# Squares alternate between partition halves, and ScalarE casts phi in a nonlocal block

**Profiler page.** How to read it: one execution, slowest core, us unless ns; L and a number is a source line. 1 busy time by engine, 2 the same in 40 slices (tenths; PEclk the granted TensorE clock), 3 DMA queues, 4 the chain that set the end, 5 groups by cost and what they waited for, 6 DMA issues and landing times.

```text
span 1304.2 us, 23089 instructions
## 1 busy us (share of the span) xinstructions
PE 1246.4 (96%) x7344; PEld 1201.6 (92%) x7344; DVE 1094.6 (84%) x2314; ACT 908.2 (70%) x2024; POOL 806.1 (62%) x616
## 2 busy tenths in 40 slices
PE   7799999999999999999999999999999999999996
PEld 7699999999989998999999999899998999998995
DVE  6788888878988899788888988889888888888894
ACT  4477667767767676777776767677676767677674
POOL 2267575676666766566666666567674775745454
PEclk9899999999999999999999999999999999999999
DMA  4657758766487755975569567586676776666755
GB/s 149 197 158 206 206 158 224 195 205 189 139 246 211 204 153 156 273 206 160 170 178 280 166 171 195 174 245 178 179 209 178 213 196 182 203 197 176 188 137 142
DMA packets 169238, 247.53 MB, mean 190 GB/s; under 512 B 26784, under 2 KB 107680, under 8 KB 169120
## 3 DMA queue, kind: packets, MB, share of 16 engines
q1 hardware_dynamic: 141536, 205.61, 57.0%
q10 hardware_dynamic: 27584, 40.46, 10.0%
HBM read 76.09 MB, written 56.62 MB: 102 GB/s over the span
## 4 chain that ended last, share of the span: by engine, by line
PE 56%; DVE 17%; SPq 8%; POOL 6%; DMA 5%; ACT 4%; issue 4%; ACTq 0%
PE ps_s L486 9%; PE ps_s L488 9%; PE ps_s L487 9%; DVE quads L862 8%; PE ps_y L486 7%; PE ps_y L488 6%; PE ps_y L487 6%; DVE prob L829 6%; SPq L312 4%; PE ps_s L494 4%; DMA xc<-x 4%; POOL pt_lo L463 3%; PE ps_t L612 2%; SPq L303 2%; ACT prob L686 2%
## 5 line engine op out<-in xcount | busy, mean ns | idle before, releaser
L463 POOL TENSOR_TENSOR pt_lo<-prob,pt_hi 128x512 fp32r<-128x512 f32 x432 | 558.9, 1297 | 326.4 <-ACT pt_hi L768 325.8
L829 DVE TENSOR_SCALAR_CACHE_REDUCE prob<-ps_s 128x768 f32<-128x768 f32 x432 | 406.5, 948 | 93.0 <-PE ps_s L488 54.1
L686 ACT ACTIVATE prob<-prob,neg_max 128x768 f32<-128x768 f32 x432 | 401.8, 930 | 37.2 <-DVE neg_max L835 34.6
L486 PE MATMUL ps_y<-pt_hi,g 128*128 128x384 f32 x864 | 326.3, 378 | 28.4 <-POOL pt_lo L463 13.8
L768 ACT ACTIVATE pt_hi<-prob 128x512 fp32r<-128x512 f32 x432 | 271.9, 629 | 115.4 <-DMA prob<-quads 90.8
L486 PE MATMUL ps_s<-phi_hi,th_hi 128*128 128x384 f32 x864 | 301.0, 348 | 13.0 <-DVE prob L829 11.7
L488 PE MATMUL ps_y<-pt_hi,g 128*128 128x384 f32 x864 | 295.2, 342 | 0.0
L487 PE MATMUL ps_y<-pt_lo,g 128*128 128x384 f32 x864 | 294.9, 341 | 0.0
L487 PE MATMUL ps_s<-phi_lo,th_hi 128*128 128x384 f32 x864 | 292.2, 338 | 0.0
L488 PE MATMUL ps_s<-phi_hi,th_lo 128*128 128x384 f32 x864 | 291.7, 338 | 0.0
L862 DVE STREAM_TRANSPOSE quads<-prob 128x768 f32<-128x768 f32 x288 | 268.8, 958 | 0.4 <-ACT prob L686 0.4
(11 more groups left out here) (93 smaller groups left out, 1527.2 us busy)
## 6 DMA issues: line engine op xcount, KB each, us to landing
prob<-quads SPq DMA_DIRECT2D x384, 144.0 KB, 3.2
prob<-quads SPq DMA_DIRECT2D x480, 72.0 KB, 2.1
prob<-quads ACTq DMA_DIRECT2D x288, 72.0 KB, 3.2
xc<-x SPq DMA_DIRECT2D x48, 384.0 KB, 6.2
g_rows<-g_stage SPq DMA_DIRECT2D x48, 384.0 KB, 4.2
g<-g_rows SPq DMA_DIRECT2D x48, 384.0 KB, 7.5
p_rows<-late SPq DMA_DIRECT2D x48, 384.0 KB, 4.7
prob<-p_rows SPq DMA_DIRECT2D x192, 96.0 KB, 2.5
```

The lines of the kernel that those rows point to most:

```text
L463: nc.gpsimd.tensor_tensor(ring_moved(pt_lo, k), moved_pair(s, k), ring_moved(pt_hi, k).bitcast(F32), ALU.subtract).then_inc(lo0_ready, 1)
L486: nc.tensor.matmul(dst, w_pair[0], x_pair[0], start=begin, stop=False)
L686: nc.scalar.activation(prob[:, s % 2, q, cols], prob[:, s % 2, q, cols], ACT.Exp, bias=neg_max[:, s % 2, q:q + 1], accum_out=part_sum[:, s ...
L829: nc.vector.tensor_scalar(prob[:, s % 2, q, part * 2 * UNIT:(part + 1) * 2 * UNIT].rearrange("p (u c) -> p u c", u=2), ps_s[:, at:at + 2, ...
```

**Starting point.**

| what | before |
|---|---|
| time, median of 3 runs | 1306.75 us (1305.19 to 1306.97) |
| the profiled execution: its time, its span | 1306.0 us, 1304.2 us |
| TensorE busy | 1246.4 us (96%) |
| VectorE busy | 1094.6 us (84%) |
| ScalarE busy | 908.2 us (70%) |
| GpSimd busy | 806.1 us (62%) |
| DMA queue of SyncE, of ScalarE | 57.0%, 10.0% of the 16 engines' span |
| joint square, issue to landing (SyncE, 384 of them) | 144 KB, median 3.2 us |
| single square (SyncE 480, ScalarE 288) | 72 KB, median 2.1 and 3.2 us |
| load of a part of g (48) | 384 KB, median 7.5 us |

**Task.**

```python
x_theta = conv1x1(x, w1, b1).reshape(B, -1, 128)      # x: (8, 256, 48, 48)
x_phi = conv1x1(x, w2, b2).reshape(B, 128, -1)
x_g = conv1x1(x, w3, b3).reshape(B, -1, 128)
att = softmax(einsum('bnc,bcm->bnm', x_theta, x_phi), axis=-1)   # 2304 x 2304 per image
y = einsum('bnm,bmc->bnc', att, x_g).reshape(B, 128, 48, 48)
return x + conv1x1(y, w4, b4)
```

**Patch.** The eight single squares of a step (`ALONE`) were all those from source quads 0 and 1; they are now those from quads 0 and 2, in an order in which neighbours differ in the half of the partitions of both source and destination. The eight joint ones come from quads 1 and 3 in the same manner. At the end of an image the load of the first part of the next g is issued behind the joint squares and the two single ones after them; it was ahead of them. Before the first step one joint square and the two late single ones go to ScalarE's queue. From the second image on, ScalarE instead of VectorE casts phi to its high part; the rest of chunk 4 is taken at tick 17 with that of chunk 5.

```diff
...
     T_SUM, T_YT, T_TURN, T_HI, T_LO, T_OUT, T_STORE = 2, LAG, 8, 9, 10, (T_PROJ + 1, T_PROJ + 4), 1
     PHI_AT = {8: (0,), 10: (1,), 12: (2,), 14: (3,), 16: (4,), 17: (5,)}
+    assert all(t > UNITS + c for t in PHI_AT for c in PHI_AT[t])
+    PHI_LO_AT = {8: (0,), 10: (1,), 12: (2,), 14: (3,), 17: (4, 5)}
     HALF = STEPS // 2
...
     LATE_PAIR = LATE_BLOCK // PAIR
     LATE_SPAN = 16
     TURN_AT = {4 + q * PARTS + k: (q, k) for q in range(MOVED) for k in range(PARTS)}
-    ALONE = 2
-    MOVES = (QUADS + ALONE) * QUADS
+    ALONE = [(0, 0), (2, 2), (0, 1), (2, 3), (0, 2), (2, 0), (0, 3), (2, 1)]
+    JOINT = [(r + 1, (b + 1) % QUADS) for r, b in ALONE]
+    assert sorted(ALONE + JOINT) == [(r, b) for r in range(QUADS) for b in range(QUADS)]
+    MOVES = MOVED * len(ALONE) + len(JOINT)
     X_AT = (3, 5)
-    LATE = [(0, 0), (0, 1)]
-    MOVE_AT = {max(TURN_AT) + 3 + i: [divmod(i + 2, QUADS)] for i in range(6)}
-    assert sum(MOVE_AT.values(), LATE) == [(r, b) for r in range(ALONE) for b in range(QUADS)] and max(MOVE_AT) < BLOCKS
+    LATE = ALONE[:2]
+    MOVE_AT = {max(TURN_AT) + 3 + i: [ALONE[i + 2]] for i in range(6)}
+    assert sum(MOVE_AT.values(), LATE) == ALONE and max(MOVE_AT) < BLOCKS
     FIRST_PROJ = [(c, part) for c in range(STEPS)
                   for part in ((0, 1, 2) if c == 0 else (1, 0, 2) if c < STEPS - 1 else (1, 2, 0))]
...
             return tensor[:, k % RING, MOVED, :, :, :].rearrange("p r j a -> p j r a")
+        def square(s, blocks, r, b):
+
+            return (prob[b * QUAD:(b + 1) * QUAD, s % 2, blocks, r * BLOCKS * QUAD:(r + 1) * BLOCKS * QUAD],
+                    quads[r * QUAD:(r + 1) * QUAD, blocks, b, :, :].rearrange("p q t a -> p q (t a)"))
+
         def late_pair(s, k):
             at = PAIR * (k - LATE_PAIR) * QUAD
...
             def move_first(steps_before, s):
                 sp.wait_ge(span_turned, MOVED * PARTS * steps_before + PARTS)
-                for r in range(ALONE):
-                    for b in range(QUADS):
-                        sp.dma_start(prob[b * QUAD:(b + 1) * QUAD, s % 2, 0, r * BLOCKS * QUAD:(r + 1) * BLOCKS * QUAD],
-                                     quads[r * QUAD:(r + 1) * QUAD, 0, b, :, :].rearrange("p t a -> p (t a)")
-                                     ).then_inc(block_moved, 16)
-
-            def move_both(steps_before, s):
+                for r, b in ALONE:
+                    into, source = square(s, slice(0, 1), r, b)
+                    sp.dma_start(into, source).then_inc(block_moved, 16)
+
+            def move_both(steps_before, s, joint=JOINT, alone=LATE):
                 sp.wait_ge(span_turned, MOVED * PARTS * (steps_before + 1))
-                for r in range(ALONE, QUADS):
-                    for b in range(QUADS):
-                        sp.dma_start(prob[b * QUAD:(b + 1) * QUAD, s % 2, 0:MOVED, r * BLOCKS * QUAD:(r + 1) * BLOCKS * QUAD],
-                                     quads[r * QUAD:(r + 1) * QUAD, :, b, :, :].rearrange("p q t a -> p q (t a)")
-                                     ).then_inc(block_moved, 16)
-                for r, b in LATE:
-                    sp.dma_start(prob[b * QUAD:(b + 1) * QUAD, s % 2, MOVED - 1, r * BLOCKS * QUAD:(r + 1) * BLOCKS * QUAD],
-                                 quads[r * QUAD:(r + 1) * QUAD, MOVED - 1, b, :, :].rearrange("p t a -> p (t a)")
-                                 ).then_inc(block_moved, 16)
+                for r, b in joint:
+                    into, source = square(s, slice(0, MOVED), r, b)
+                    sp.dma_start(into, source).then_inc(block_moved, 16)
+                for r, b in alone:
+                    into, source = square(s, slice(MOVED - 1, MOVED), r, b)
+                    sp.dma_start(into, source).then_inc(block_moved, 16)
             def send_late(steps_before):
...
             for part in range(GPARTS):
                 load_g(0, part, first=True)
             move_first(0, 0)
-            move_both(0, 0)
+            move_both(0, 0, joint=JOINT[:-1], alone=())
             send_late(0)
             def step(n, s, first=False, last=False):
...
                 fetch_late(STEPS * n + s, s)
                 if has_next(s, last):
                     move_first(STEPS * n + s + 1, (s + 1) % STEPS)
+                    move_both(STEPS * n + s + 1, (s + 1) % STEPS)
                     if s == STEPS - 1:
                         load_g(n + 1, 0)
-                    move_both(STEPS * n + s + 1, (s + 1) % STEPS)
-                    if s == STEPS - 1:
                         load_g(n + 1, 1)
                 load_res(n, s, row)
                 for c, _t in proj_chunks(s, last):
...
                     if s == SPLIT_STEP + 1 and t == LATE_THETA and not last:
                         rest_of_theta(n + 1, STEPS - 1)
                     if s == SPLIT_STEP and not last:
-                        for c in PHI_AT.get(t, ()):
+                        for c in PHI_LO_AT.get(t, ()):
                             rest_of_phi(n + 1, c)
...
                     nc.scalar.activation(g_stage[:, c % 2, :, 0, :], src.rearrange("p (b m) -> p b m", m=MID), ACT.Identity,
                                          bias=b3c[:, 0:1]).then_inc(g_rounded, 1)
+            def round_phi(n, c, dubs_before):
+
+                cols = slice(c * COLS, (c + 1) * COLS)
+                act.wait_ge(phi_staged, STEPS * n + c + 1)
+                act.wait_ge(scores_ready, dubs_before + (GROUP - 1) * DUBS + c // 2 + 1)
+                nc.scalar.activation(phi_hi[:, cols], phi[:, cols], ACT.Copy).then_inc(phi_rounded if c < HALF else phi2_rounded, 1)
+
             def exponentials(blocks_before, s, q, part):
                 if part == EXP_ORDER[q][0]:
...
                 if (r, b) == MOVE_AT[min(MOVE_AT)][0]:
                     act.wait_ge(span_turned, MOVED * PARTS * (steps_before + 1))
-                act.dma_start(prob[b * QUAD:(b + 1) * QUAD, s % 2, MOVED - 1, r * BLOCKS * QUAD:(r + 1) * BLOCKS * QUAD],
-                              quads[r * QUAD:(r + 1) * QUAD, MOVED - 1, b, :, :].rearrange("p t a -> p (t a)")
-                              ).then_inc(block_moved, 16)
+                into, source = square(s, slice(MOVED - 1, MOVED), r, b)
+                act.dma_start(into, source).then_inc(block_moved, 16)
             def out_half(k):
...
             for q in range(GROUP):
                 for part in EXP_ORDER[q]:
                     exponentials(0, 0, q, part)
-            for r, b in sum(MOVE_AT.values(), []):
+            act.wait_ge(span_turned, MOVED * PARTS)
+            into, source = square(0, slice(0, MOVED), *JOINT[-1])
+            act.dma_start(into, source).then_inc(block_moved, 16)
+            for r, b in sum(MOVE_AT.values(), LATE):
                 move_square(0, 0, r, b)
             def step(n, s, first=False, last=False):
...
                     if t in MOVE_AT and has_next(s, last):
                         for r, b in MOVE_AT[t]:
                             move_square(g_step + 1, (s + 1) % STEPS, r, b)
+                    if s == SPLIT_STEP and not last:
+                        for c in PHI_AT.get(t, ()):
+                            round_phi(n + 1, c, STEP_DUBS * (g_step + 1))
                     if t == T_STORE and g_step >= 2:
                         store(*divmod(g_step - 2, STEPS))
                     for c, at in proj:
...
                                                scalar=b3c[:, 0:1], in1=g_stage[:, c % 2, :, 0, :].bitcast(F32),
                                                op0=ALU.add, op1=ALU.subtract).then_inc(g_staged, 1)
-            def split_phi(n, c):
+            def split_phi(c):
                 cols = slice(c * COLS, (c + 1) * COLS)
-                dve.wait_ge(phi_staged, STEPS * n + c + 1)
+                dve.wait_ge(phi_staged, c + 1)
                 nc.vector.tensor_copy(phi_hi[:, cols], phi[:, cols]).then_inc(phi_rounded if c < HALF else phi2_rounded, 1)
-                if n == 0 and c < HALF:
-                    dve.wait_ge(phi_rounded, HALF * n + c + 1)
+                if c < HALF:
+                    dve.wait_ge(phi_rounded, c + 1)
                     nc.vector.tensor_tensor(phi_lo[:, cols], phi[:, cols], phi_hi[:, cols].bitcast(F32),
                                             ALU.subtract).then_inc(phi_ready, 1)
...
             for c in range(STEPS):
                 if c == 0:
                     theta_chunk(0, c, prologue=True)
-                    split_phi(0, c)
+                    split_phi(c)
                 else:
-                    split_phi(0, c)
+                    split_phi(c)
                     if c < STEPS - 1:
                         theta_chunk(0, c, prologue=True)
                     if c % 2 == 0:
...
                             theta_chunk(n + 1, c)
                         if t == at + 3:
                             rest_of_g(n + 1, c)
-                    if s == SPLIT_STEP and not last:
-                        for c in PHI_AT.get(t, ()):
```

(1 more changed line is left out.)

**Effect.** New time over old: 0.9965, so close to no change.

| | before | after |
|---|---|---|
| median of 20 runs each | 1307.96 us (1303.65 to 1310.84) | 1303.59 us (1297.63 to 1307.14) |
| ratio, 95% interval | | 0.9965 [0.9955, 0.9975] |
| span of the profiled execution | 1304.2 us | 1300.9 us |
| VectorE, ScalarE busy | 1094.6, 908.2 us | 1080.6, 925.4 us |
| TensorE, GpSimd busy | 1246.4, 806.1 us | 1251.7, 802.4 us |

The kernel is faster by 0.35%: 4.4 us by the medians, 4.6 us by the ratio. Busy time moved from VectorE (14.0 us less) to ScalarE (17.2 us more). The cast of a chunk of phi takes 516 ns (median) on ScalarE and took 352 ns on VectorE; 42 of them moved, six in each of seven split steps, where VectorE's averaged 492 ns and ScalarE's average 520 ns.

What follows compares the result with a forecast made beforehand. The prediction took TensorE, busy 96% of the span, as the bound. Cast 3.5, prologue 1.2 and squares 1.5, less 1.5 us for ScalarE's casts, gave 4.7 us less: 1302 us, range 1294 to 1310 us.

Steps and rivals of the forecast that it cites:

- The cast: Split step: with phi's cast on ScalarE, which already feeds GpSimd, about 0.5 us less per image, 3.5 us in all.
- The 1.5 us taken off: On ScalarE: its casts of phi stand ahead of its own roundings, a loss of 1.5 us subtracted from the savings.
- A saving that runs through to the end: Split steps: about 0.5 us saved in each was counted in full towards the total time, 7 x 0.5 = 3.5 us.
- Prologue: Before the first step: three issues go from SyncE to ScalarE's queue, 0.605 us each; some 1.2 us come off.
- Squares: Square transfers and image border: ScalarE's 90.8 us wait may shrink by a quarter, mostly hidden by TensorE; about 1.5 us.
- The rival: Image borders: g's first part about 6 us later, TensorE waits 1.5 us at each of seven, 1312 us; slower: 0.22.

**Why the prediction came out right, and which of its steps did not.**

**The total.** Forecast was 4.7 us less, 1302 us; measured are 4.4 us less, 1303.59 us, within the range of 1294 to 1310 us. That range holds the time before, 1307.96 us, as well. It is partly luck that the total was met to within 2 us: the saving of the cast was put too low, a loss that was taken off did not show, and one that nobody had counted took its place.

**What carries the gain.** The main cause is that ScalarE casts phi: with nothing else changed, the stretch around each split step (the step of an image in which phi is split) falls from 27.81 to 27.17 us, in all seven images, 4.5 us in all. But it doesn't reach the end by itself: with the cast alone the kernel took 1307.32 us, by the ratio only about 1.0 us less than before (0.9992, interval 0.9977 to 1.0006). With squares, g and prologue changed and the cast left on VectorE it took 1306.0 us (0.9987, 0.9977 to 0.9997). Both together give 0.9965, so taking the cast out of the changed kernel costs about 2.9 us of its 4.6 (by the two intervals about 1 to 5 us).

**The cast, forecast at 0.5 us per image and 3.5 us.** The mechanism was right, the size a little low: it is 0.64 us in the split stretch. The forecast had GpSimd's queue as the reason: the rest of the probabilities stands there behind phi's rest, which waits for the cast. TensorE's wait for it fell from 1.01 to 0.26 us in the fifth image's split step. When VectorE was given six casts of the same size for nobody, the stretch took 27.44 us: 0.37 of the 0.64 us come from GpSimd no longer waiting for VectorE's turn, 0.27 from VectorE's own freed time. Those casts took half as long again as the ones they stood for (30.6 against 20.7 us in all), so the second share is rather too high.

**The 1.5 us taken off for ScalarE's casts ahead of its own roundings.** This term did not show as a loss. The delay is there: counted from the copy of y, ScalarE's rounding behind the first cast was finished 0.41 us later than before (9.02 against 8.61 us). But GpSimd still stood at phi's rest then, so TensorE didn't wait for it, and the 0.64 us are what remains with all six casts on ScalarE.

**A saving that runs through to the end: the step that failed.** The forecast added the savings of the split steps up as if each reached the end. With the cast alone about 1.0 of 4.5 us did. At the image border the shortened step met the load of a chunk of x, 384 KB just ahead of four parts of g in the queue, which GpSimd needs at tick 3 of step 0. Counted from the copy of y that opens the split step, GpSimd got that chunk after 55.3 us before and after 55.3 us with the cast alone (means of six images, single ones 53.9 to 56.4), although the split step was 0.64 us shorter. With the cast alone the seven steps behind the border took 182.8 us instead of 178.1. With that chunk loaded in the split step of the image before they took 174.4, and the cast was worth 4.6 us (1307.09 to 1302.49 us, on a chip where the kernel before took 1309.77) instead of 1.0. The gap of 3.6 us is just larger than its uncertainty of about 3.3, so the load of x is the likely place of the loss and not one shown beyond doubt. Why more of the cast's saving gets through in the changed kernel, whose chunk is loaded at the border as before, stays open. A hint is that GpSimd got it there after 55.0 us with the cast and 55.6 us without, in single profiles.

**Prologue, 1.2 us.** The working doesn't give that number: three issues at 0.605 us are 1.8 us, and ScalarE's queue already carried six squares there. The first copy of y came 0.85 us earlier (83.49 to 82.64 us). But kernels with the old prologue show 82.56 to 83.80 and those with the new one 81.79 to 83.06, so its size is uncertain.

**Squares, 1.5 us, with a quarter off ScalarE's wait.** The wait fell from 90.8 to 70.5 us, 22%. What that is worth was not separated from the prologue: squares, g and prologue are together worth 1.7 us without the cast. The squares' landing hardly changed (3.2 to 3.1 us median).

**The rival, g issued late and TensorE waiting 1.5 us at each border.** Its cost did not reach the time, and the trace after has no wait of TensorE that is put down to a load of g. With g's first part put back ahead of the joint squares the kernel took 1303.88 us (0.9968 against 0.9965). In the profiles the late g makes the steps behind the border 6.9 us longer and the last steps 7.5 us shorter, so the sum stays.

**What to carry to other kernels.**

A wait costs everything that stands behind it in the same queue: look for an instruction whose operand another, busier engine makes, and let the engine make it that feeds the queue anyway. A saving in one stage counts only as far as the next arrival that doesn't move with it, here probably a load at an image border, so follow it with a mark that occurs once a step, and look for the stretch that grows by what another lost. Two changes that are each worth little alone can be worth more together when one shortens a stage and the other clears the place where its gain was lost: here the cast alone was worth 1.0 us, the early load of x alone 3.0 us, and both 7.9 us, by ratios whose intervals are about 2 us to each side.

**What the runs showed of the hardware.**

A cast of 128 x 384 fp32 to fp32r took 516 ns on ScalarE (median; 507 to 549) and 352 ns on VectorE. VectorE's time went with what GpSimd did. In the seven split steps before, the 21 casts that VectorE began while GpSimd was idle took 0.32 to 0.35 us. The 21 that it began while GpSimd was at an instruction took 0.63 to 0.68 us, and each ended 0.21 to 0.23 us after that instruction. The casts for nobody show the same: 14 took 0.34 or 0.35 us, and the 28 begun while GpSimd worked took 0.65 to 1.39 us and ended 0.21 or 0.22 us after its instruction. So in these steps the move to ScalarE cost little per cast (means of 520 and 492 ns). No run here separates what this meeting of the two engines is worth in the time.

With squares that alternate between the halves ScalarE waited 70.5 to 79.1 us for squares in four kernels (77.9 with g ahead as before); with squares as before it waited 87.7 to 94.3 us in four. The Trainium skill (SBUF — State Buffer, Door 1: The DMA port swizzle) says that bit 6 of the partition number picks which of a cluster's two ports a transfer uses, so that partitions 32 apart share a port and those 64 apart don't. The lower wait agrees with that in its direction, but these are single profiles, the median landing moved by only 0.1 us, and no run here separates the ports from the order of issue.
